# Low parts of y for the output projection computed on POOL instead of VectorE

### What is the reference?

```python
y = (Y_diag + Y_off).reshape(b, l + pad, NH, HD) + D_res
y = y[:, :l].reshape(b, l, DIN)                 # DIN = 8192
y = y * jax.nn.silu(gate)
yg = y.reshape(b, l, G, GROUP_SIZE)             # 8 groups of 1024
var = jnp.mean(yg * yg, axis=-1, keepdims=True)
y = (yg * jax.lax.rsqrt(var + EPS)).reshape(b, l, DIN) * norm_w
return y @ out_proj_w.T
```

### What does the change do?

VectorE's two low-part subtractions, the early one (tiles 0 to 6 of chunk 0) and the one of each chunk, go to POOL. The early one stands on POOL after the low part of wo and ahead of the next group's exponents; where a next group follows, it waits for x_ok as well (y_lo shares its memory with thx, which the silu of x reads). low_o goes ahead of the exponents too. The inverse root of a chunk now comes on POOL after the low part of the chunk that follows.

```diff
                 e.tensor_tensor(y[:, TPG - 1, :], y[:, TPG - 1, :], yt[:, :], ALU.mult).then_inc(y_ok, 1)
 
-            def prepare_early(g):
-
-                e.wait_ge(yhi_early, done(g + 1))
-                e.wait_ge(pe_out, done(g * CH))
-                k = slice(0, TPG - 1)
-                e.tensor_tensor(y_lo[:, 0, k, :], y[:, k, 0:P], y_hi[:, 0, k, :].bitcast(F32),
-                                ALU.subtract).then_inc(ylo_early, 1)
-
             def prepare(q, c):
                 r = c % 2
-                k = slice(TPG - 1, TPG) if c == 0 else slice(0, TPG)
-                e.wait_ge(yhi_ok, done(q + 1))
-                e.wait_ge(pe_out, done(q - 1) if c >= 1 else done(q))
-                e.tensor_tensor(y_lo[:, r, k, :], y[:, k, c * P:(c + 1) * P], y_hi[:, r, k, :].bitcast(F32),
-                                ALU.subtract).then_inc(ylo_ok, 1)
                 e.wait_ge(ysq_ok, done(q + 1))
                 e.wait_ge(pe_var, done(q - 1) if c >= 1 else done(q))
                 e.tensor_reduce(ysum[:, r, :], e2[:, :, :].rearrange("p k t -> p t k"), AX.X, ALU.add).then_inc(ysum_ok, 1)
@@ -1234,8 +1221,6 @@
                 if not last:
                     taps_x(m)
                 recur(n)
-                if last:
-                    prepare_early(g)
                 y_direct(n)
                 if last:
                     low_base()
@@ -1244,8 +1229,6 @@
                     silu_x(m, n + 1)
                 y_carried(n)
                 gate_last(n)
-                if not last:
-                    prepare_early(g)
                 for c in range(CH):
                     q = g * CH + c
                     prepare(q, c)
@@ -1358,7 +1341,7 @@
 
         @block.gpsimd
         def _(e):
-            for s in (c_half, wx_lo_ok, wz_lo_ok, wo_lo_ok, xsd_ok, acol_ok, wexp_ok, y_add, y_ok, e2_free, rstd_ok, ln_r, m_lo1,
+            for s in (c_half, ylo_ok, ylo_early, wx_lo_ok, wz_lo_ok, wo_lo_ok, xsd_ok, acol_ok, wexp_ok, y_add, y_ok, e2_free, rstd_ok, ln_r, m_lo1,
                       m_lo3, m_lo2, m_z):
                 e.sem_inc(s, 1)
             e.memset(halfneg[:, :], -0.5).then_inc(c_half, 1)
@@ -1403,6 +1386,28 @@
                 e.wait_ge(y_add, done(n + 1))
                 e.wait_ge(z_ok, done(n + 1))
                 e.tensor_tensor(y[:, ds(k, 1), :], y[:, ds(k, 1), :], yt[:, :].unsqueeze(1), ALU.mult).then_inc(y_ok, 1)
+
+            def split_early(g, m, last):
+
+                e.wait_ge(yhi_early, done(g + 1))
+                e.wait_ge(pe_out, done(g * CH))
+                if not last:
+                    e.wait_ge(x_ok, done(m + 1))
+                k = slice(0, TPG - 1)
+                e.tensor_tensor(y_lo[:, 0, k, :], y[:, k, 0:P], y_hi[:, 0, k, :].bitcast(F32),
+                                ALU.subtract).then_inc(ylo_early, 1)
+
+            def split_y(q, c):
+                r = c % 2
+                k = slice(TPG - 1, TPG) if c == 0 else slice(0, TPG)
+                e.wait_ge(yhi_ok, done(q + 1))
+                e.wait_ge(pe_out, done(q - 1) if c >= 1 else done(q))
+                e.tensor_tensor(y_lo[:, r, k, :], y[:, k, c * P:(c + 1) * P], y_hi[:, r, k, :].bitcast(F32),
+                                ALU.subtract).then_inc(ylo_ok, 1)
+
+            def root(q, c):
+                e.wait_ge(ms_ok, done(q + 1))
+                e.tensor_tensor(rstd[:, c:c + 1], ms[:, c:c + 1], halfneg[:, c:c + 1], ALU.pow).then_inc(rstd_ok, 1)
 
             def ff_low_1(i, rows):
                 e.wait_ge(m_hi1, done(i + 1))
@@ -1458,19 +1463,25 @@
                 if not last:
                     low_x(m + 1)
                     low_z(m + 1)
+                low_o(n - 1, TPG - 1)
+                split_early(g, m, last)
+                if not last:
                     exponents(n)
-                low_o(n - 1, TPG - 1)
                 for c in range(CH):
                     q = g * CH + c
-                    if last and c >= 1:
-                        ln_root(c - 1, c - 1)
-                    e.wait_ge(ms_ok, done(q + 1))
-                    e.tensor_tensor(rstd[:, c:c + 1], ms[:, c:c + 1], halfneg[:, c:c + 1], ALU.pow).then_inc(rstd_ok, 1)
+                    split_y(q, c)
+                    if last and c >= 2:
+                        ln_root(c - 2, c - 2)
+                    if c >= 1:
+                        root(q - 1, c - 1)
                     if not last and c == 5:
                         low_x(m + 2)
                     if last and c == 1:
                         ff_low_1(0, P)
                         ff_low_3(0, P)
+                if last:
+                    ln_root(CH - 2, CH - 2)
+                root(g * CH + CH - 1, CH - 1)
                 if last:
                     ln_root(CH - 1, CH - 1)
```

More of the change, by code:

```diff
@@ L970, in _ @@
             for s in (h_lo_ok, wdt_lo_ok, par_ok, sp, dt_cp, taps, tapsc, x_ok, c_ok, z_ok, btok_ok, g_ok, xs_ok, rec,
-                      gl_ok, y_diag, e2_off, ylo_ok, ylo_early, m_blo, m_flo, ysum_ok, ms_ok, acc_ok, ln_st, ln_mv, ln_ve, ln_ok, m_xlo, m_m1, m_m3,
+                      gl_ok, y_diag, e2_off, m_blo, m_flo, ysum_ok, ms_ok, acc_ok, ln_st, ln_mv, ln_ve, ln_ok, m_xlo, m_m1, m_m3,
                       m_m2, m_si, m_g, m_glo, m_r):
```

### What does the profiler show before the change?

One profiled execution on the slowest core, in us unless ns is written; L12 is line 12 of the kernel. 1 busy time (PEld: TensorE's weight loads), 2 busy tenths in 40 slices (PEclk: granted clock), 3 DMA queues, 4 the chain that ended last, 5 costly groups with the idle time before them and its releaser, 6 DMA issues.

```text
span 1818.6 us, 32926 instructions
## 1 busy us (share of the span) xinstructions
PE 1763.6 (97%) x10359; PEld 1480.6 (81%) x10359; DVE 1392.7 (77%) x1503; ACT 1127.5 (62%) x2125; POOL 721.1 (40%) x696
## 2 busy tenths in 40 slices
PE   6999999999999999999999999999999999799998
PEld 5788788888888888878887888888887887678877
DVE  7788868886888778886888688877888688874444
ACT  3788638873788368854887388827885488332221
POOL 1356225541555136512662156414661356323310
PEclk8999999999999999999999999999999999899999
DMA  4233113220232022301331133202330233102201
GB/s 161 97 117 103 42 37 118 103 76 25 90 121 98 6 83 107 121 17 52 110 115 58 35 98 105 97 6 96 112 104 22 71 100 107 45 16 81 78 19 41
DMA packets 58054, 140.42 MB, mean 77 GB/s; under 512 B 7120, under 2 KB 18672, under 8 KB 49840
## 3 DMA queue, kind: packets, MB, share of 16 engines
q1 hardware_dynamic: 58032, 140.13, 23.1%
HBM read 137.49 MB, written 2.62 MB: 77 GB/s over the span
## 4 chain that ended last, share of the span: by engine, by line
PE 75%; issue 11%; DVE 8%; POOL 4%; ACT 1%; SPq 0%; DMA 0%; DVEq 0%; POOLq 0%; ACTq 0%
PE pz L433 7%; PE pz L435 7%; PE pz L434 7%; PE px L433 7%; PE px L435 7%; PE px L434 7%; PE pd L510 6%; PE pw L520 4%; PE pw L499 4%; PE pd L533 4%; PE pd L535 4%; PE pd L534 4%; PE pw L490 3%; DVE ysum L1093 2%; DVE u L982 1%
## 5 line engine op out<-in xcount | busy, mean ns | idle before, releaser
L765 ACT ACTIVATE L<-Ab,a_col 128x128 f32<-128x128 f32 x1024 | 306.9, 388 | 13.4 <-POOL a_col L1385 5.8
L982 DVE SCALAR_TENSOR_TENSOR u<-px,convx,u 128x1022 f32<-128x1022 f32 (+2 forms) x216 | 276.1, 1278 | 26.0 <-DVE u L982 10.0
L433 PE MATMUL pz<-hT_hi,wz_hi 128*128 128x512 f32 (+1 forms) x664 | 272.6, 410 | 0.9 <-DVE u L982 0.9
L433 PE MATMUL px<-hT_hi,wx_hi 128*128 128x512 f32 (+1 forms) x664 | 268.0, 404 | 0.4 <-DVE u L982 0.4
L435 PE MATMUL px<-hT_hi,wx_lo 128*128 128x512 f32 (+1 forms) x664 | 261.5, 394 | 0.0
L435 PE MATMUL pz<-hT_hi,wz_lo 128*128 128x512 f32 (+1 forms) x664 | 260.9, 393 | 0.0
L434 PE MATMUL pz<-hT_lo,wz_hi 128*128 128x512 f32 (+1 forms) x664 | 259.7, 391 | 0.0
L434 PE MATMUL px<-hT_lo,wx_hi 128*128 128x512 f32 (+1 forms) x664 | 259.5, 391 | 0.0
L1018 DVE TENSOR_TENSOR L<-L,G 128x1024 f32<-128x1024 f32 x128 | 168.5, 1355 | 89.8 <-ACT L L777 89.8
L533 PE MATMUL pd<-wo_hi,y_hi 128*128 128x512 f32 x512 | 205.0, 400 | 4.1 <-DVE y_lo L1081 4.1
L294 POOL TENSOR_TENSOR xsd<-xs,w_st 128x384 f32<-128x384 f32 x126 | 102.2, 832 | 252.8 <-DVE xs L1024 252.8
(11 more groups left out here) (166 smaller groups left out, 3649.5 us busy)
## 6 DMA issues: line engine op xcount, KB each, us to landing
Ab<-acum_scr SPq DMA_DIRECT2D x64, 1024.0 KB, 4.6
wx_raw<-in_wpair SPq DMA_DIRECT2D x73, 256.0 KB, 3.0
wz_raw<-in_wpair SPq DMA_DIRECT2D x73, 256.0 KB, 3.1
wo_raw<-in_wo SPq DMA_DIRECT2D x64, 256.0 KB, 2.6
wx_raw<-in_w1T SPq DMA_DIRECT2D x10, 256.0 KB, 2.9
wz_raw<-in_w3T SPq DMA_DIRECT2D x10, 256.0 KB, 2.9
wo_raw<-in_w2T SPq DMA_DIRECT2D x10, 256.0 KB, 2.9
y<-in_hT SPq DMA_DIRECT2D x4, 512.0 KB, 5.9
```

The lines of the kernel that those rows point to most:

```text
L433: e.matmul(ps[0:rows, b, :], w_hi[:, k, 0:rows], hT_hi[:, k, t], start=(k == 0), stop=False)
L765: a = e.activation(L[:, h, c, :], Ab[:, h, c * P:(c + 1) * P], ACT.Relu, bias=a_col[:, c, h:h + 1], scale=-1.0)
L982: e.scalar_tensor_tensor(u3[:, :, back:LEN], ps[:, :, 0:LEN - back], w(TAPS - 1 - back), u3[:, :, back:LEN], ALU.mult, ALU.add).then_inc(s ...
```

### How fast was the old version?

| | before |
|---|---|
| median of 3 runs | 1820.05 us (1818.72 to 1822.41) |
| time of the profiled execution | 1820.41 us |
| its span in the profile | 1818.6 us |
| PE busy | 1763.6 us (97%) |
| VectorE (DVE) busy | 1392.7 us (77%) |
| ScalarE (ACT) busy | 1127.5 us (62%) |
| POOL busy | 721.1 us (40%) |
| PE's waits for y_lo at line 533 | 4.1 us in 7 waits |
| PE's waits for ysum at line 540 | 13.3 us in 18 waits |

### Faster or slower?

The edit cost 1.6% of the run time.

The changed kernel takes 1849.53 us (median of 6 runs, 1848.02 to 1851.07); the kernel before takes 1822.2 us (6 runs, 1818.72 to 1822.41). The ratio is 1.0155, with a 95% interval of 1.0142 to 1.0168: 27.3 us slower.

The account below looks back on a forecast made before the run. The prediction took PE to bound the kernel at the end of each group. From 1820 us it added 29.5 us for seven groups (4.2 us each) and took off 2.5 us for the last: 1847 us, range 1831 to 1858.

Parts of the forecast that it names:

- the gain in the last group: Last group, which computes no exponents: gains about 2.5 us at its waits for sums.
- What bounds: End of each group: PE bounds, waiting only 0.63 us for chunk 1's sum; little of VectorE's saved 1.1 to 1.2 us counts.
- The delay of a_col: Group end: a_col moves from 386.62 to about 391.8, decay arguments from 387.00 to 392.4, chunk 0's last high part 4.45 us late.
- the later end if two-input work on VectorE slows it: POOL's early low part ends at 391.3 to 392.2, at 392.2 if VectorE's two-input work slows it.
- PE's wait: Group end: PE passes the squares 3.3 us later, at 403.6 for 400.34; its wait becomes about 4.5 us.
- The clock: Behind PE's longer wait in each group: the half clock costs an estimated 1.6 us.
- The second wait of a group: PE's second wait in each group, 0.67 us, should vanish.
- The sum: Loss of 4.2 us per group, 29.5 us for seven groups, less 2.5 us in the last group: 1847 us.
- The strongest way to the other side: ScalarE's delay absorbed before chunk 1's sum, giving 1810 us; faster by over 0.2% had chance 0.06.
- its two terms: In the 1810 us case, PE's waits for y_lo (4.1 us in all) and sums (13.3 us) disappear.

### Why was the prediction right?

The prediction was 1847 us against 1820 us; its path holds in the seven groups, and one of its terms, the gain in the last group, came out in size by luck.

The measured cause: in the changed kernel POOL computes the early low part of chunk 0 (tiles 0 to 6), which has to wait for the silu of x, ahead of the copy of a_col that ScalarE needs for the next group. ScalarE therefore starts 5.3 us late on 4.8 us of work, and the high part and the squares that PE needs stand behind that work. With the exponents put ahead of it again and all low parts left on POOL, the kernel took 1815.15 us against 1818.25 us for the kernel before on the same chip; as it stands it takes 1849.53 us against 1822.2 us.

- **What bounds.** The prediction said that PE bounds, that it waits little for VectorE, and that the work taken from VectorE is hardly on its path. Right: VectorE lost 61 us of work and the kernel still got slower. With only the chunks' low parts on POOL and the early one left on VectorE, where nothing is delayed, the kernel gained 11.0 us (1807.23 us against 1818.25 us).
- **The delay of a_col.** It was forecast to start 5.2 us late, ScalarE's decay arguments 5.4 us late and the high part of chunk 0's last tile 4.45 us late. Measured relative to the silu of x: 4.6, 5.3 and 4.2 us. The forecast left room for a collision of POOL with VectorE's two-input work ("the later end if two-input work on VectorE slows it"). The collision is there, but the early low part itself was not slowed (2.13 us); VectorE's add took 2.13 us instead of 0.96, and the a_col copy 0.93 us instead of 0.20. The sum came out nearly the same by another split.
- **PE's wait.** Forecast 4.5 us per group at the sums of squares, which PE passes 3.3 us late; measured 1.45 + 2.63 = 4.1 us, passed 3.0 us late.
- **The clock.** Forecast 1.6 us per group; measured 5 to 12 matmuls per group at a granted clock of 0.50, 61 in seven groups, 0.20 us slower each: 1.7 us of PE's time on average. From one output projection to the next it was 198.8 to 198.9 us behind 5 or 7 slow matmuls and 200.3 to 200.4 us behind 12, against 195.1 us before. So the one term of 1.6 us stands for two different cases.
- **The second wait of a group** (0.67 us before, at the sum of squares of chunk 3) vanished, as forecast, in groups 0 to 6.
- **The sum.** Forecast 4.2 us per group. Up to the last group the trace of the changed kernel is 30.75 us behind, 4.39 us per group, and at the end of the span 28.4 us, so 2.3 us came back.
- **The last group.** Forecast 2.5 us back, at its waits for sums. This step did not happen: these waits are 3.93 us in all before and 4.15 us after. The first two got shorter or went, the later ones grew. The last group gave back only 0.9 us in all. The other 1.4 us come from behind it: both kernels wait 2.25 us at line 566, and behind this wait six matmuls of 512 columns ran slow in the kernel before and none in the changed kernel. So the size came out by luck. The lines are PE's waits for sums in the last group, before and then after (the first one before was 2.71 us), and the wait at line 566 with the second matmul of 512 columns behind it, before and after.

```profile
1586.50 0.38 PE L540 MATMUL pw<-const,ysum 128*128 128x2 f32 x2 [0.73 <-DVE ysum L1093]
1598.60 0.38 PE L540 MATMUL pw<-const,ysum 128*128 128x2 f32 x2 [0.32 <-DVE ysum L1093]
1610.71 0.38 PE L540 MATMUL pw<-const,ysum 128*128 128x2 f32 x2 [0.17 <-DVE ysum L1093]
...
1601.57 0.39 PE L540 MATMUL pw<-const,ysum 128*128 128x2 f32 x2 [1.93 <-DVE ysum L1080]
1627.61 0.38 PE L540 MATMUL pw<-const,ysum 128*128 128x2 f32 x2 [1.28 <-DVE ysum L1080]
1640.52 0.38 PE L540 MATMUL pw<-const,ysum 128*128 128x2 f32 x2 [0.94 <-DVE ysum L1080]
...
1620.65 0.33 PE L566 MATMUL px<-const,acc 128*128 128x128 f32 x1 [2.25 <-DVE acc L1172]
1622.69 0.63 PE L434 MATMUL px<-hT_lo,wx_hi 128*128 128x512 f32 x1
...
1650.45 0.33 PE L566 MATMUL px<-const,acc 128*128 128x128 f32 x1 [2.25 <-DVE acc L1159]
1652.04 0.40 PE L434 MATMUL px<-hT_lo,wx_hi 128*128 128x512 f32 x1
```

Two further runs bear on the mechanism. With only the early part moved, the kernel took 1862.92 us, since VectorE then still computes y_lo of chunk 1 in front of its sum: the chunks' half of the change hides part of the harm that the early half does. With no work moved and only the exponents held back until the silu of x, it took 1834.88 us, where that high part came 1.5 us late instead of 4.2 us. So a late a_col alone, with no work moved, costs 16.6 us.

The strongest way to the other side, that ScalarE's delay would be absorbed before chunk 1's sum, did not occur: ScalarE had only 0.96 us of slack there. Its price of 1810 us does not follow from its two terms either: waits of 4.1 and 13.3 us off 1820 us give about 1803 us.

The collision of POOL with VectorE was a smaller cost beside the main one. With the exponents first, leaving the early low part on POOL cost 7.9 us against leaving it on VectorE (1815.15 us against 1807.23 us). In the trace VectorE's add is 1.17 us longer there and the high part 1.1 us late; that this accounts for all of the 7.9 us is not shown.

The share of the clock in the changed kernel stays open, as its clock fell in each of the seven groups. A part of the answer is in the kernel that only held the exponents back. There the same wait of 2.70 us was followed by 5 to 7 slow matmuls in five groups and by none in two. From one output projection to the next it was 197.3 to 197.4 us with the slow ones and 196.6 us without: 0.7 to 0.8 us for the clock, less than the slow matmuls add, since the second wait of 0.7 us is gone where they are.

### What carries over to other kernels?

Work moved to an idle engine also moves everything that stands behind it in that engine's order. Before the move, list what the engine does next in that place and who waits for it, here two instructions of 0.2 us on which 4.8 us of ScalarE's work and then PE hang, and put the short thing that others wait for ahead of the long one. Split such a change by its parts: here one half was worth -11.0 us alone and the other +44.7 us, and the fastest kernel measured is the one with the good half only. And look for an engine's idle time by the wait in front of one instruction: ScalarE was 62% busy, and its slack where it mattered was 0.96 us.

### What did the runs show of the hardware?

A subtraction of two SBUF operands on POOL (GpSimd) and an add of two SBUF operands on VectorE did not share time; they took turns. In the changed kernel POOL's early low part ran from 393.39 to 395.52; VectorE's add (line 1072) began at 394.21 and ended at 396.34, 0.82 us after POOL's, where alone it takes 0.96 us, as this line of the kernel before shows:

```profile
390.50 0.96 DVE L1072 TENSOR_TENSOR yt<-yt,e 128x768 f32<-128x768 f32 x1
```

The subtraction was not stretched: its 2.13 us for 896 columns are in proportion to the 2.41 us for 1,024. Then the a_col copy on POOL, begun at 395.47, ended at 396.40, just behind the add. The Trainium skill, page "SBUF — State Buffer", section "SBUF: two separate sides", describes an exclusive lock on a port pair that VectorE and GpSimd share, held for the whole instruction, also for a VectorE instruction with two SBUF inputs against a GpSimd one that reads SBUF. The trace agrees, with these times.

The sum of squares on VectorE, with one operand, ran beside POOL's low part at about its old duration (1.95 to 2.04 us; its median before is 1.98 us), and the low part took 2.36 to 2.42 us beside it: no turns there.

The clock did not answer to the length of the wait alone. Its two levels are 2.4 GHz (1.00 in the rows) and 1.2 GHz (0.50). With the exponents first, PE waited 1.51 to 1.53 us at the same place in each of the seven groups, and the clock fell in one of them, for 7 matmuls; here are its windows, before and behind the wait:

```profile
398.00:400.90 2.90, 1.39 (x9) 1.16 (x8) 2.90 (x3) 2.90 (x6) 1.66 (x1) 0.99 0.00 0
400.90:403.90 3.00, 3.00 (x8) 2.30 (x7) 2.26 (x4) 1.41 (x2) 2.28 (x2) 0.50 0.00 0
```

With the exponents only held back, a wait of 2.70 us in each of the seven groups brought the clock down in five of them. In the changed kernel the same two waits in every group (they agree to 0.01 us) were followed by 5 to 12 slow matmuls. What decides between these cases, the runs do not show.
